# The last stage of a two-layer transformer kernel: additions of expert results by chunks of two tiles, and their new places among the late gates

**Trace summary.** How to read it: one execution, slowest core, us unless ns; L and a number is a source line. 1 busy time by engine, 2 the same in 40 slices (tenths; PEclk the granted TensorE clock), 3 DMA queues, 4 the chain that set the end, 5 groups by cost and what they waited for, 6 DMA issues and landing times. The chain is left out here.

```text
span 1165.1 us, 24953 instructions
## 1 busy us (share of the span) xinstructions
PE 1051.7 (90%) x9247; PEld 781.0 (67%) x9247; DVE 881.9 (76%) x1610; ACT 697.4 (60%) x1135; POOL 603.2 (52%) x637
## 2 busy tenths in 40 slices
PE   5899997689997899778999989698997899999995
PEld 5677776534444567456777766497774788888883
DVE  5589998879998987667888888588966555555538
ACT  4564772889985556367888876385444354454530
POOL 4444446334454733357888887313685355555510
PEclk9999998799999999978999999658999899999998
DMA  8573531879886013222222220385796477778878
GB/s 312 191 253 110 167 101 41 157 212 227 223 223 186 24 61 109 83 63 56 56 56 57 56 56 2 108 332 184 194 267 229 160 235 241 242 233 286 318 269 302
DMA packets 133819, 194.63 MB, mean 167 GB/s; under 512 B 68102, under 2 KB 70316, under 8 KB 132904
## 3 DMA queue, kind: packets, MB, share of 16 engines
q1 hardware_dynamic: 117368, 149.45, 42.3%
q0 software_dynamic: 8544, 24.68, 6.9%
q10 hardware_dynamic: 7792, 18.96, 5.1%
HBM read 127.47 MB, written 44.48 MB: 148 GB/s over the span
## 5 line engine op out<-in xcount | busy, mean ns | idle before, releaser
L470 PE MATMUL ps_y<-kv,toep 128*128 128x288 f32 x640 | 156.7, 407 | 3.4 <-DMA toep<-taps_padded 2.3
L470 PEld LDWEIGHTS ps_y<-kv,toep 128*128 128x128 f32 x640 | 121.1, 190 | 38.4 <-DMA toep<-taps_padded 4.1
L1679 POOL TENSOR_TENSOR vw<-at_pf,kw 128x1024 bf16<-128x1024 f32 x64 | 136.4, 2132 | 2.7 <-ACT kw L1739 2.7
L164 POOL TENSOR_TENSOR kv<-kx 128x1024 f32<-128x1024 f32 x32 | 60.6, 1893 | 84.2 <-DVE outT L524 37.8
L2665 POOL DMA_INDIRECT expert_results<-e_yo,target x47 | 69.8, 1484 | 55.5 <-ACT e_yo L2712 55.5
L1735 ACT ACTIVATE at_pf<-ps_st 128x1024 f32<-128x1024 f32 x64 | 65.5, 1023 | 39.4 <-PE ps_st L1875 35.7
L1786 DVE TENSOR_REDUCE at_negmax<-ps_s 128x4 f32<-128x1024 f32 x64 | 78.4, 1225 | 2.5 <-PE ps_s L1836 0.6
L1147 PEld LDWEIGHTS ps_eg<-e_xT,e_w 128*128 128x128 bf16 x1128 | 69.0, 100 | 14.9 <-DVE e_w L2766 2.5
L1147 PE MATMUL ps_eg<-e_xT,e_w 128*128 128x128 bf16 x1128 | 73.1, 223 | 4.0 <-DVE e_xT L2773 4.0
L1147 PE MATMUL ps_eu<-e_xT,e_w 128*128 128x128 bf16 x1128 | 72.3, 222 | 0.0
L2766 DVE COPY e_w<-expert_weights 128x4096 bf16 x47 | 57.7, 1227 | 18.4 <-issue 18.4
(11 more groups left out here) (444 smaller groups left out, 3052.8 us busy)
## 6 DMA issues: line engine op xcount, KB each, us to landing
e_parts<-down_parts SPq DMA_DIRECT2D x47, 512.0 KB, 4.5
w_raw<-in_L_ffn_w ACTq DMA_DIRECT2D x32, 512.0 KB, 4.4
toep<-taps_padded SPq DMA_DIRECT2D x32, 256.0 KB, 3.5
f_draw<-in_L_ffn_rw SPq DMA_DIRECT2D x16, 512.0 KB, 4.6
down_parts<-f_dparts SPq DMA_DIRECT2D x16, 512.0 KB, 2.9
expert_weights<-expert_results SPq DMA_DIRECT2D x16, 512.0 KB, 9.6
x_res<-in_x SPq DMA_DIRECT2D x4, 1024.0 KB, 11.3
c_in<-in_ctx SPq DMA_DIRECT2D x4, 1024.0 KB, 14.3
```

What stands on the lines that cost most here:

```text
L164: pool.tensor_tensor(pairs[:, :, :, 0:HD0], x[:, :, 0:HD0].unsqueeze(2).broadcast_to([P, ROWS_N, WIDE, HD0]), sliding_rows(x, 0, 1, WIDE), ...
L470: last = pe.matmul(y[:, l * B:(l + 1) * B, :, WIDE - 1:], toep[h % 2][:, (DC - 1 - l + m) * P:(DC - l + m) * P], kv[h % 2][:, m * B:(m + 1 ...
L1679: pool.tensor_tensor(pl[u % 4][:, :, :, :], pf[u % 2][:, :, :, :], ph[u % 4][:, :, :, :], ALU.subtract)\
```

**Timings so far.**

- device time, median of 3: 1163.91 us
- device time of the profiled execution: 1166.8 us
- its span in the trace: 1165.1 us
- PE busy: 1051.7 us (90%)
- VectorE (DVE) busy: 881.9 us (76%), 1610 instructions
- ScalarE (ACT) busy: 697.4 us (60%)
- mean DMA rate over the span: 167 GB/s

**Task.**

```python
def _L1_ffn_ref(x, wa, rg, rgb, rw1, rb1, rw2, rb2, sg, sgb, sw1, sb1, sw2, sb2):
    def _experts_all(x, g, gb, w1, b1, w2, b2):
        y = jax.nn.gelu(jnp.einsum('bsd,edf->bsef', x, g) + gb, approximate=False)
        y = y * (jnp.einsum('bsd,edf->bsef', x, w1) + b1)
        return jnp.einsum('bsef,efd->bsed', y, w2) + b2
    aff = jax.nn.sigmoid(jnp.einsum('bsd,de->bse', x, wa))
    topk_p, topk_i = jax.lax.top_k(aff, K)                      # K = 2 of 16 experts
    ...
    routed = jnp.einsum('bsed,bse->bsd', _experts_all(x, rg, rgb, rw1, rb1, rw2, rb2), combine)
    shared = jnp.sum(_experts_all(x, sg, sgb, sw1, sb1, sw2, sb2), axis=2)   # 2 shared experts
    return x + shared + routed
```

**Modification.** The results of a chunk are added by one instruction for each of its two slots, 1024 elements wide, in place of one for each tile and slot, 512 wide. These additions come in another order among the late steps: chunk 0 before the second gate of the first late chunk, one chunk after it, three between the gate and the low half and one after the shared additions of the first late chunk, and the last three after the last low half. The shared part of the last chunk is now added behind the results of all chunks and not ahead of its own. A chunk is stored by one DMA of 512 KB, the last one by two of 256 KB as its shared parts come in.

```diff
-        TILES = [c * ST + s for c in ORDER for s in range(ST)]
+        out_chunk = out.rearrange("b s d -> (b s) d").rearrange("(i t p) d -> i p t d", p=P, t=ST)
...
-            for n, t in enumerate(TILES):
+            for n, c in enumerate(ORDER[:-1]):
                 sp.wait_ge(done, n + 1)
+                sp.dma_start(out_chunk[c, :, :, :], x[:, c * ST:(c + 1) * ST, :]).then_inc(out_stored, 16)
+            for s in range(ST):
+                t = ORDER[-1] * ST + s
+                sp.wait_ge(shared_added, ST + s + 1)
                 sp.dma_start(out_dram[t * P:(t + 1) * P, :], x[:, t, :]).then_inc(out_stored, 16)
-            sp.wait_ge(out_stored, 16 * NT)
+            sp.wait_ge(out_stored, 16 * (CH - 1 + ST))
...
             def add_shared(i):
+                if i:
+                    dve.wait_ge(done, CH)
                 for s in range(ST):
                     t = LATE[i] * ST + s
                     dve.wait_ge(late_psum, i * ST + s + 1)
                     dve.tensor_tensor(x[:, t, :], x[:, t, :], psD[s][:, :], ALU.add).then_inc(shared_added, 1)
 
             def add_results(n):
-                t, late_n = TILES[n], n - (NT - len(LATE) * ST)
-                if late_n >= 0:
-                    dve.wait_ge(shared_added, late_n + 1)
-                dve.wait_ge(got_loaded[t // ST], 32)
-                dve.tensor_tensor(x[:, t, :], x[:, t, :], got[:, t, 0, :], ALU.add).then_inc(first_added, 1)
+                tiles = slice(ORDER[n] * ST, (ORDER[n] + 1) * ST)
+                if n == CN:
+                    dve.wait_ge(shared_added, ST)
+                dve.wait_ge(got_loaded[ORDER[n]], 32)
+                dve.tensor_tensor(x[:, tiles, :], x[:, tiles, :], got[:, tiles, 0, :], ALU.add).then_inc(first_added, 1)
                 dve.wait_ge(first_added, n + 1)
-                dve.tensor_tensor(x[:, t, :], x[:, t, :], got[:, t, 1, :], ALU.add).then_inc(done, 1)
+                dve.tensor_tensor(x[:, tiles, :], x[:, tiles, :], got[:, tiles, 1, :], ALU.add).then_inc(done, 1)
 
             late_gate(0, 0)
             late_low_part(0, 0)
+            dve.wait_ge(mid_loaded, 16 * NT)
+            add_results(0)
             late_gate(0, 1)
             late_low_part(0, 1)
-            dve.wait_ge(mid_loaded, 16 * NT)
-            add_results(0)
             add_results(1)
             late_gate(1, 0)
-            for n in range(2, 5):
-                add_results(n)
+            add_results(2)
+            add_results(3)
             late_low_part(1, 0)
             add_shared(0)
-            add_results(5)
-            add_results(6)
+            add_results(4)
             late_gate(1, 1)
             late_low_part(1, 1)
-            for n in range(7, 12):
+            for n in range(5, CH):
                 add_results(n)
-            add_results(12)
-            add_results(13)
             add_shared(1)
-            add_results(14)
-            add_results(15)
```

**After the run.** The edit hardly moved the run time (-0.37%).

| | before | after |
|---|---|---|
| device time, median of 20 runs | 1164.87 us (1161.61 to 1169.21) | 1161.49 us (1156.82 to 1165.67) |
| ratio after / before, 95% interval | | 0.9963 (0.9950 to 0.9976) |
| device time of the profiled execution | 1166.8 us | 1165.67 us |
| its span | 1165.1 us | 1163.9 us |

By the ratio the kernel is 0.37% faster, about 4.3 us of 1164.87 (2.8 to 5.8 by the interval); the plain difference of the two medians is 3.4 us, or 0.29%, which lies inside that interval. The two profiled spans differ by only 1.2 us, and tell little: single executions of one kernel scatter by 8 to 9 us over the whole length of the program. Far ahead of the change, in code that it doesn't touch, the profile after is already 3.9 us late. The view is that of one group of matmuls, in the kernel before and then in the kernel after: durations in ns, then the first and the last start.

The account below looks back on a forecast made before the run. VectorE was taken to set the end; 4.5 us less behind the last low half and a gate 0.5 later sum to -4.0 us, span end 1161.1, time 1160.0 us, range 1158.0 to 1163.0.

Parts of the forecast that it names:

- VectorE was to set the end: End of program: after its last low half (1149.42) VectorE works without a gap to 1162.58; TensorE's last product ends near 1152.
- A chunk was to cost 2.44 us: Result additions on VectorE: 1024-wide additions make a chunk cost 2.44 us in place of 2.66, 0.22 saved per chunk.
- Behind the last low half there were to be 8.7 us: VectorE's end: three chunks, the shared additions and about 0.1 make 8.7 us where 13.2 stood, 4.5 less.
- The last gate was to slip by 0.5 us: Last late gate: it starts at about 1147.7 in place of 1147.16, as loads land near 1130 to 1131.
- a chain of 17.3 us: First load pair's landing to last gate: five chunks (12.2), two gates, two low halves, a 0.7 wait and the shared additions.
- The feared way to slower: First addition, ahead of a gate: a pair landing near 1137 moves later gates over 6 us, time about 1166; slower 0.06.
- The sum was -4.0 us: Whole change: -4.5 behind the last low half plus 0.5 of gate slip, just past 0.3% (3.5 us).
- the 2.5 us from VectorE's end to the end of the span: Last store: after VectorE's end at 1162.58 it takes 2.5 us, to 1165.1, in the kernel before.

**Why the prediction was right, and the one term that was off.**

In the late shared experts VectorE does two kinds of steps that TensorE's next products wait for, the gates and the low halves; in between and behind them it adds the experts' results. The main cause: behind the last low half VectorE works without a gap to the end, and the change leaves six tiles of results there in place of nine. The work moved ahead (2.7 us more between the first and the last late gate) fell into idle time of VectorE, which shrank there from 6.13 to 3.56 us, so that the last gate stood 21.33 us behind the first one before and after. The order alone, with additions as narrow as before, shortened the way from the last gate to VectorE's end from 15.42 to 11.54 us (3.88); width took it to 10.78 (0.76 more). Putting one chunk's additions back behind the last low half lengthened the stretch from the first late gate to the end by 2.41 us, the cost of exactly one chunk, with the gate unmoved.

- VectorE was to set the end, and not TensorE or the stores: right. With 16 stores of 256 KB in place of 7 of 512 KB and 2 of 256 KB the stretch was 34.70 us beside 34.67.
- A chunk was to cost 2.44 us in place of 2.66: it cost 2.40. The 1024-wide addition takes 1.22 us where the row of an older stage had 1.24. The Trainium skill (VectorE: DVE Perf Modes, "The TRN2 errata — SBUF-src ops pay a fixed extra latency per instruction") gives (N + 151) / 0.96 ns for a float32 addition of N elements for each partition, and 691 ns at 512. At 1024 the formula makes 1224 ns, an estimate. The traces agree: 692 before and 1225 after for the second addition of a pair.
- Behind the last low half there were to be 8.7 us in place of 13.2, 4.5 less: measured 8.52 in place of 13.16, 4.64 less. Right.
- The last gate was to slip by 0.5 us, as the first pair of loads would land late and a chain of 17.3 us hangs on it. This term missed in the profiled kernel: the slip was 0. The chain was sized well, 17.34 us from the first addition (1132.22) to the end of the fifth chunk (1149.56); 0.43 us of it was a wait for gelu that the forecast hadn't counted, and the cheaper additions made up for a part of that. But the first addition started 2.99 us behind the first late gate, and not 4 to 5, so that 1.00 us of idle time was left. The forecast had the pair ready 6.5 to 7.5 us behind the issue of the first load (1130 to 1131, against 1123.5), and it was ready after 5.42. That is in part the execution's luck: in the four profiled kernels that load alike and have wide additions in this order or nearly so, the first addition started 2.99 to 3.58 us behind the first gate and the last gate stood at 21.33 or 21.34, and in the one with narrow additions it started at 4.62. The mechanism is real. With the additions narrow, in an execution with the landing at 4.62 us, the gate slipped by 1.34; with a megabyte of extra loads ahead and the first addition at 7.17 us it slipped by 2.58.
- The feared way to slower, a pair that lands only near 1137 and moves all late gates by over 6 us, did not come. No run had so late a landing. With the first addition 4.18 us later than after the change the last gate slipped by 2.58 us, the delay less 1.4 to 1.6 of idle time. By that, a landing 11.2 us behind the first gate would cost 6.6 to 6.8 us, an estimate, so the price was about right.
- The sum was -4.0 us. The trace shows -4.60, the ratio of the times 0.37%, which is 4.3 us (2.8 to 5.8). The forecast time of 1160.0 stands beside 1161.49 measured. The base had moved as well: the median of before is 1164.87 over 20 runs, and was 1163.91 over the three that the forecast started from. In the stretch that the forecast was made from it was 0.6 us too small, 0.5 of it the slip of the gate that did not come. In the time of the whole program the gain is known to 1.5 us either way only: the ratio is past 0.3%, but the lower end of its interval and the difference of the medians (3.4 us) are not.

What the forecast put no price on: the change also moves the shared additions of the last chunk behind all results, and they are still done tile by tile. The forecast kept the 2.5 us from VectorE's end to the end of the span, and it was 2.56. With the shared additions put back ahead of the last chunk's results, so that a wide addition is the last step, it was 3.20. That is why wide additions in the old order gained 0.92 us on VectorE and only 0.26 at the end (3.18 from VectorE's end to the end of the span). Most stores wait in the same queue behind the loads, which the landing times of the seven large stores after show (us from issue to landing):

```profile
L2701 SPq DMA_DIRECT2D out<-expert_weights x7: 372/471/2567, 1142.1 to 1157.6; - x7
...
DMA to landing us min/median/max: 3.6/10.4/11.7
```

The last two, issued when the queue is nearly empty, landed in 2.1 us:

```profile
L2705 SPq DMA_DIRECT2D out<-expert_weights x2: 345/345/345, 1160.8 to 1161.4; - x2
...
DMA to landing us min/median/max: 2.1/2.1/2.1
```

The Trainium skill (DMA: Bandwidth & Descriptors, "Queues, rings and completion order") has each DMA engine take the descriptors of a ring in order, which agrees with the 10.4 us (the median) of stores that stand behind loads and the 2.1 us of those that don't. The size of a store is not what makes the difference: with all stores of 256 KB, the first fourteen had a median of 9.2 us and the last two 2.1. The queue runs nearly empty only shortly ahead of the last stores. The DMA share, the last column but one of the windows after, is still 0.80 in the one that ends 1.3 us ahead of VectorE's end (the columns: window, its length, busy us and instructions of PE, PEld, DVE, ACT and POOL, the granted clock, DMA share, GB/s):

```profile
1155.00:1158.00 3.00, 0.65 (x3) 0.10 (x1) 2.97 (x4) 0.00 (x0) 0.00 (x0) 1.00 1.02 394
1158.00:1160.00 2.00, 0.00 (x0) 0.00 (x0) 1.97 (x2) 0.00 (x0) 0.00 (x0) 0.83 0.80 302
1160.00:1162.00 2.00, 0.00 (x0) 0.00 (x0) 1.30 (x3) 0.00 (x0) 0.00 (x0) 0.50 0.28 105
```

With two more loads, one megabyte, ahead of all others in the queue the last stores landed in 2.5 us, and the way from VectorE's end to the span's end grew from 2.56 to 3.03. How much further VectorE's end could come forward before the queue sets the end was not tried.

**What to carry to other kernels.**

When one engine runs to the end without a gap, count the work that stands behind its last forced wait: each piece moved ahead of that wait is worth its full time, as long as idle time there remains (here 2.40 us for 2.41). Size that idle time from the landing of the data that the moved work needs, and take the spread of the landing between executions into the range. Let the last instruction free the smallest piece that is still to be stored: a wider one may save time on its engine and give most of it back in the last store.

**What the runs showed of the hardware.**

- An addition of 1024 float32 elements from SBUF took 1.22 us and one of 512 took 0.69, and merging two into one saved 0.13 us (2.66 us to 2.40 for the additions of a chunk, which are two instructions in place of four).
- The first pair of loads, two DMAs of 512 KB, was ready between 5.42 and 6.44 us behind its first issue in five kernels that load in the same way (5.42 after the change, 6.44 with the narrow additions in the new order, 5.45, 6.01 and 5.55 in the others), each profiled once. The issue itself came 2.41 to 2.43 us ahead of the first late gate in four of them and 1.82 in the fifth, the one with narrow additions. The landing's spread of 1.0 us is as large as the idle time that shields the last gate.
- One megabyte of extra loads ahead moved the first addition by 4.18 us. At the 386 GB/s that the kernel before moved from 1134 to 1140 it would be 2.7 us, an estimate; a later issue has 0.56 of the rest, and the other 0.9 us was not settled.
